# A recommender tower on one core: an early order for tiles 1 to 3, three scanned tables in place of four, and tile 1's block numbers from TensorE in place of a broadcast load

### Which function is being tuned?

```python
e = jnp.stack([tbl_0[ids[:, 0]], tbl_1[ids[:, 1]], ..., tbl_31[ids[:, 31]]], axis=1)  # 2048 x 32 x 64
s = jnp.sum(e, axis=-1)
z = s[:, ROW] * s[:, COL]                      # the 496 pairs i < j
h = jnp.concatenate([z, dense_ctx], axis=1)    # 512 wide
h = jnp.maximum(h @ W_top1 + b_top1, 0.0)      # 512 x 512
h = jnp.maximum(h @ W_top2 + b_top2, 0.0)      # 512 x 256
y = h @ W_top3                                 # 256 x 1
```

### What was edited?

The scanned tables become three, used from tiles 2, 3 and 4 on, so the tiles take 18, 18, 16, 14, 12, 12, 12 and 12 gathers, or 114, and 27 pieces are loaded and summed. For the steps in which tiles 1 to 3 are formed, all engines get an order of their own (`early_step` on TensorE): the second layer of tile t and most lookups stand ahead of what needs the gathered rows of t+1, the first half of tile t+1's first layer is done before its second half is there, and the third layer is two matmuls instead of a weighing on VectorE. All pieces are summed within these three steps, in the places that PLAN gives. Tile 1's block numbers are spread by 24 matmuls and copied by ScalarE in 12 instructions; their broadcast load is dropped, and the second half of the first layer's weights is loaded earlier.

```diff
@@ -41,8 +41,10 @@
-SCANNED = GATHERED[:-5:-1]
-FIRST_TILE = [2, 2, 3, 6]
+SCANNED = GATHERED[:-4:-1]
+FIRST_TILE = [2, 3, 4]
+EARLY = 3
 NS = len(SCANNED)
 SCAN_ROWS = 99
 THIRDS, THIRD = 3, 33
@@ -50,7 +52,7 @@
 PIECES = 9
 PIECE_ROWS = SCAN_ROWS // PIECES
 KEY_STEP = 128
-PLAN = {0: (8, 2, 4), 1: (4, 2, 4), 2: (3, 0, 0), 3: (0, 0, 4), 4: (2, 0, 3)}
+PLAN = [(0, 7, 2, 0), (3, 2, 2, 2), (4, 3, 2, 0)]
 SCANS = [sum(first <= t for first in FIRST_TILE) for t in range(TILES)]
 GATHERS = [(NG - n) * TILE_CHUNKS for n in SCANS]
@@ -100,11 +102,9 @@
 LOOK_ORDER = [(t, False, i) for t in range(2) for i in range(LOOKS)]
-for step in range(TILES):
-    if step + 1 < TILES:
-        LOOK_ORDER += [(step + 1, True, j) for j in range(scan_banks(step + 1))]
-    if step + 2 < TILES:
-        LOOK_ORDER += [(step + 2, False, i) for i in range(LOOKS)]
+for step in range(TILES - 1):
+    LOOK_ORDER += [(step + 1, True, j) for j in range(scan_banks(step + 1))]
+    LOOK_ORDER += [(step + 2, False, i) for i in range(LOOKS if step + 2 < TILES else 0)]
 LOOK_NUMBER = {look: n for n, look in enumerate(LOOK_ORDER)}
...
@@ -386,9 +387,8 @@
             sp.dma_start(ones_sb[:, :], ones.bitcast(bf16)).then_inc(const_in, 16)
             load_first_weights(0)
             load_dense(0)
+            load_first_weights(1)
             sp.wait_ge(blocks_stored, 32)
-            load_blocks(1)
-            load_first_weights(1)
             load_rows(1)
             sp.dma_start(b1_sb[:, :], b1).then_inc(bias_in, 16)
             sp.dma_start(b2_sb[:, :], b2).then_inc(bias_in, 16)
@@ -405,11 +405,11 @@
                          ).then_inc(keys_stored, 16)
             sp.wait_ge(tables_split, LOOKS)
             load_scanned(0)
-            load_scanned(1)
             sp.wait_ge(keys_stored, 32)
             load_keys(2)
             sp.wait_ge(onehot_built, 1)
             load_blocks(3)
+            load_scanned(1)
             for t in range(TILES):
                 if t + 3 < TILES:
                     sp.wait_ge(row_picked, LOOK_NUMBER[t + 1, False, LOOKS - 1] + 1)
@@ -467,6 +467,14 @@
                 act.activation(pack_of(onehot[:, 0, :, :].rearrange("p s n -> p (s n)"), q, 1), distance[:, q % 2, :, :],
                                ACT.Relu, bias=one_of_p, scale=-1.0).then_inc(act_onehot_built, 1)
+            def copy_blocks(q):
+                for j in range(2):
+                    act.wait_ge(blocks_spread, 2 * (PACKS + q) + j + 1)
+                    act.activation(pack_of(block_all[:, 1, :], q, 1)[:, 2 * j:2 * j + 2, :],
+                                   ps_spread[q % 2][j][:, :].rearrange("p (g n) -> p g n", g=2), ACT.Copy
+                                   ).then_inc(blocks_copied, 1)
             def copy_rows(i):
                 act.wait_ge(rows_spread, i + 1)
                 act.activation(row_all[:, 0, 2 * i:2 * i + 2, :].rearrange("p q n -> p (q n)"), ps_rows[i][:, :], ACT.Copy
@@ -506,14 +514,26 @@
                 first_onehot(2 * i)
                 first_onehot(2 * i + 1)
                 copy_rows(i)
+            for q in range(PACKS):
+                copy_blocks(q)
             copy_sums(1, small_sums)
             copy_right(0, 0)
             copy_sums(2, other_sums)
             copy_right(0, 1)
             act.wait_ge(bias_in, 32)
-            for t in range(TILES - 2):
+            for t in range(EARLY):
                 first_units(t, 0)
-                if t >= 1:
+                first_units(t, 1)
+                copy_sums(2 * t + 3, small_sums)
+                copy_right(t + 1, 0)
+                second_units(t, 0)
+                second_units(t, 1)
+                copy_results(t, t + 1)
+                copy_sums(2 * t + 4, other_sums)
+                copy_right(t + 1, 1)
+            for t in range(EARLY, TILES - 2):
+                first_units(t, 0)
+                if t > EARLY:
                     copy_results(t - 1, t)
                 first_units(t, 1)
                 copy_sums(2 * t + 3, small_sums)
...
@@ -586,7 +606,10 @@
             def build_onehot(t):
                 b = t % 2
-                dve.wait_ge(broadcast_in[b], (t + b) // 2 * 32)
+                if t == 1:
+                    dve.wait_ge(blocks_copied, 2 * PACKS)
+                else:
+                    dve.wait_ge(broadcast_in[b], t // 2 * 32)
                 dve.tensor_scalar(onehot[:, b, :, :].rearrange("p s n -> p (s n)"), block_all[:, b, :], block_of_p, None,
                                   ALU.is_equal).then_inc(onehot_built, 1)
@@ -677,9 +700,9 @@
             summed = [0]
-            def sum_pieces(t, place):
-                for _ in range(PLAN[t][place] if t in PLAN else 0):
+            def sum_pieces(count):
+                for _ in range(count):
                     s, k = divmod(summed[0], PIECES)
                     sum_scanned(s, k)
                     summed[0] += 1
...
@@ -758,24 +782,37 @@
             pick_rows(1, 0)
             pick_rows(1, 1)
             pick_rows(1, 2)
-            for t in range(TILES - 2):
+            for t in range(EARLY):
+                onehot_at, gather_at, split_at, end_at = PLAN[t]
                 build_onehot(t + 2)
-                if t >= 1:
-                    weigh_units(t - 1)
                 if SCANS[t + 1]:
                     build_scan_onehot(t + 1)
-                sum_pieces(t, 0)
+                sum_pieces(onehot_at)
+                pick_scan_rows(t + 1)
+                pick_rows(t + 2, 0)
+                pick_rows(t + 2, 1)
+                multiply_pairs(t + 1, 0)
+                pick_rows(t + 2, 2)
+                sum_pieces(gather_at)
+                sum_gathered(t + 1, 0)
+                split_gathered(t + 1)
+                sum_pieces(split_at)
+                multiply_pairs(t + 1, 1)
+                sum_pieces(end_at)
+            for t in range(EARLY, TILES - 2):
+                build_onehot(t + 2)
+                if t > EARLY:
+                    weigh_units(t - 1)
+                build_scan_onehot(t + 1)
                 pick_scan_rows(t + 1)
                 sum_gathered(t + 1, 0)
                 split_gathered(t + 1)
-                sum_pieces(t, 1)
                 pick_rows(t + 2, 0)
                 pick_rows(t + 2, 1)
                 multiply_pairs(t + 1, 0)
                 pick_rows(t + 2, 2)
                 multiply_pairs(t + 1, 1)
-                sum_pieces(t, 2)
             t, b = LAST, 1
@@ -868,8 +905,17 @@
                                          sums_t[:, :], start=True, stop=True)
                 last.then_inc(pairs_in_psum, 1)
+            def third_layer_units(t):
+                if t >= 1:
+                    pe.wait_ge(y_copied, t)
+                for k in range(NT2):
+                    pe.wait_ge(h2_ready, t * NT2 + k + 1)
+                    last = pe.matmul(ps_y, W3_sb[:, k:k + 1], h2[:, k, :], start=(k == 0), stop=(k == NT2 - 1))
+                last.then_inc(y_in_psum, 1)
             def third_layer(t, ps=ps_y):
-                pe.wait_ge(h2_total_ready, t + 1)
+                pe.wait_ge(h2_total_ready, t + 1 - EARLY)
                 if t >= 1:
                     pe.wait_ge(y_copied, t)
                 pe.matmul(ps, one_of_p, h2_total[:, :], start=True, stop=True).then_inc(y_in_psum, 1)
@@ -888,8 +934,7 @@
                 wait_first_half(t)
                 for n in range(KT):
                     if n == KT - 1:
-                        if t >= 1:
-                            third_layer(t - 1)
+                        third_layer(t - 1)
                         look_up_scanned(t + 1)
                     first_layer_part(t, n, (0, 1))
                     if n == 0:
@@ -906,29 +951,63 @@
                                      start=(k == 0), stop=(k == KT - 1))
                 last.then_inc(h2_in_psum, 1)
+            def early_step(t):
+                pe.wait_ge(h1_ready, (t + 1) * KT)
+                look_up_scanned(t + 1)
+                sums_of_small(t + 1)
+                pe.wait_ge(onehot_built, t + 2)
+                look_up(t + 2, 0)
+                look_up(t + 2, 1)
+                pair_factors(t + 1, 0)
+                if t == 0:
+                    pe.wait_ge(weights_in, 32)
+                second_layer_part(t, 0)
+                look_up(t + 2, 2)
+                second_layer_part(t, 1)
+                wait_first_half(t + 1)
+                first_layer_part(t + 1, 0, (0, 1))
+                first_layer_part(t + 1, 1, (0, 1))
+                third_layer_units(t)
+                pe.wait_ge(y_copied, t + 1)
+                first_layer_part(t + 1, 2, (0, 1))
+                sums_of_others(t + 1)
+                pair_factors(t + 1, 1)
+                first_layer_part(t + 1, 3, (0, 1))
+                pe.wait_ge(z_ready, t * 3 + 6)
+                first_layer_part(t + 1, 0, (2, 3))
+                first_layer_part(t + 1, 1, (2, 3)).then_inc(h1_in_psum, 1)
+                first_layer_part(t + 1, 2, (2, 3))
```

(59 more changed lines are left out.)

### Where does the old version spend its time?

The page is one execution under the profiler, slowest core; times in us unless marked ns, Lnnn a source line. Parts: engine busy times, 40 slices in busy tenths (PEclk is TensorE's granted clock), DMA queues, the critical chain, the costliest instruction groups (busy, mean ns, idle before and its releaser), DMA issues.

```text
span 186.1 us, 2502 instructions
## 1 busy us (share of the span) xinstructions
PE 140.8 (76%) x906; PEld 105.7 (57%) x906; DVE 123.1 (66%) x220; ACT 57.4 (31%) x120; POOL 110.7 (60%) x110
## 2 busy tenths in 40 slices
PE   0843125996006991999749999998999899999795
PEld 0411013763004670868446787686777768779684
DVE  3799985568819799658974665699969656324000
ACT  3899402023000310042203322412431242242342
POOL 2778777878777787777877787788778300000000
PEclk9999999999755897599987999999999999999999
DMA  6999999999999999999994931780420100000000
GB/s 186 347 376 386 370 381 364 321 305 371 379 377 376 356 337 374 377 310 321 384 346 111 366 87 29 260 261 14 88 62 14 21 7 0 0 0 0 4 0 0
DMA packets 19984, 40.32 MB, mean 217 GB/s; under 512 B 4804, under 2 KB 8036, under 8 KB 19972
## 3 DMA queue, kind: packets, MB, share of 16 engines
q1 hardware_dynamic: 16256, 36.56, 57.2%
q0 software_dynamic: 3392, 3.48, 7.0%
q10 hardware_dynamic: 324, 0.13, 0.3%
HBM read 39.97 MB, written 0.18 MB: 216 GB/s over the span
## 4 chain that ended last, share of the span: by engine, by line
PE 50%; POOL 19%; DVE 16%; issue 7%; DMA 4%; ACT 3%
POOL gathered L452 19%; PE ps_h1b L879 10%; DVE scan_parts L667 8%; PE ps_h L905 8%; PE ps_h1a L879 6%; PE ps_look L836 4%; PE ps_s L905 4%; DMA gathered<-in_tbl,index 3%; DVE onehot L590 3%; PE ps_look L821 3%; PE ps_h1a L1021 2%; PE ps_left L867 2%; PE ps_s L844 2%; PE ps_right L867 1%; DMA index<-in_ids_rows 1%
## 5 line engine op out<-in xcount | busy, mean ns | idle before, releaser
L452 POOL DMA_INDIRECT gathered<-in_tbl,index x106 | 110.5, 1043 | 35.2 <-issue 32.0
L667 DVE TENSOR_REDUCE scan_parts<-rows 128x11 f32<-128x704 f32 x36 | 30.0, 878 | 1.4 <-DMA rows<-in_scan_tables 1.1
L879 PE MATMUL ps_h1b<-z,W_sb 128*128 128x256 f32 x104 | 28.6, 423 | 0.0
L608 DVE SCALAR_TENSOR_TENSOR picked<-row_all,ids_sb,ps_look 128x512 bf16<-128x512 uint8 x24 | 17.3, 745 | 13.7 <-PE ps_look L821 13.6
L879 PE MATMUL ps_h1a<-z,W_sb 128*128 128x256 f32 x104 | 24.8, 391 | 1.6 <-issue 1.5
L879 PEld LDWEIGHTS ps_h1b<-z,W_sb 128*128 128x128 f32 x104 | 22.1, 217 | 3.4
L879 PEld LDWEIGHTS ps_h1a<-z,W_sb 128*128 128x128 f32 x104 | 20.1, 195 | 5.0 <-issue 2.3
L821 PE MATMUL ps_look<-onehot,sum_parts 128*32 128x256 bf16 x192 | 9.2, 298 | 10.2 <-DVE sum_parts L585 10.2
L729 DVE TENSOR_REDUCE sum_parts<-rows 128x8 f32<-128x512 f32 (+1 forms) x23 | 15.9, 742 | 1.4 <-DMA rows<-in_small_tables 1.4
L905 PE MATMUL ps_h<-h,W_sb 128*128 128x256 f32 x56 | 15.6, 428 | 0.0
L836 PE MATMUL ps_look<-scan_onehot,scan_parts 128*99 128x256 bf16 x57 | 8.2, 293 | 8.4 <-DVE scan_parts L585 7.3
(11 more groups left out here) (110 smaller groups left out, 177.4 us busy)
## 6 DMA issues: line engine op xcount, KB each, us to landing
rows<-in_scan_tables SPq DMA_DIRECT2D x36, 352.0 KB, 13.1
block_all<-blocks_dram SPq DMA_DIRECT2D x14, 768.0 KB, 12.1
rows<-in_small_tables SPq DMA_DIRECT2D x11, 320.0 KB, 5.9
rows<-in_small_tables SPq DMA_DIRECT2D x12, 256.0 KB, 6.5
gathered<-in_tbl,index POOLq DMA_INDIRECT x106, 2.4
row_all<-row_dram SPq DMA_DIRECT2D x28, 48.0 KB
W_sb<-in_W SPq DMA_DIRECT2D x4, 256.0 KB, 13.4
keys_all<-keys_dram SPq DMA_DIRECT2D x3, 192.0 KB, 7.5
```

What stands on the lines that cost most here:

```text
L452: pool.indirect_dma_start(gathered[:, b, n, :], None, tables[GATHERED[f]], bass.IndirectOffsetOnAxis(index[:, t * TILE_CHUNKS + c, f:f + 1 ...
L608: dve.scalar_tensor_tensor(picked[:, b, 2 * i:2 * i + 2, :].rearrange("p q n -> p (q n)"), row_all[:, b, 2 * i:2 * i + 2, :].rearrange("p ...
L667: dve.tensor_reduce(scan_parts[:, s, first:first + PIECE_ROWS], scan_rows[s % 2][:, k * PIECE_ROWS * DIM:(k + 1) * PIECE_ROWS * DIM].rearr ...
L879: last = pe.matmul(ps_first(t, n), W1_sb[:, k, n * P:(n + 1) * P], z[:, t % 2, k, :], start=(k == 0), stop=(k == KT - 1))
```

### How fast was the old version?

| what | value |
|---|---|
| median of 3 runs | 188.06 us (187.5 to 188.81) |
| the profiled execution's own time, its span | 187.88 us, 186.1 us |
| busy: TensorE, VectorE, ScalarE, GpSimd | 140.8, 123.1, 57.4, 110.7 us |
| TensorE busy, 0 to 105 us / 105 to 186 us | 64.3 / 76.5 us |
| ScalarE busy, 20 to 30 us | 1.19 us |
| mean granted clock of TensorE | 0.936 of full speed; 0.50 in 50 to 60 us, 0.57 in 75 to 80 us, 0.66 in 95 to 100 us |
| DMA | 40.3 MB; near 375 GB/s and saturated until about 95 us, then mostly idle |
| gathers (line 452) | 106, mean 1043 ns busy each |
| pieces of scanned tables (line 667) | 36, mean 878 ns each; 352 KB each to load |
| block numbers of a tile (line 342) | 2 loads of 768 KB |
| chain of waits, by engine | TensorE 50%, GpSimd 19%, VectorE 16%, issue 7%, DMA 4%, ScalarE 3% |

### Faster or slower?

Change in run time: -4.0%.

The changed kernel took 180.66 us (median of 4 runs, 179.93 to 181.24) against 188.26 us before (187.5 to 188.81): a ratio of 0.9597, with a 95% interval of 0.9546 to 0.9648, or 7.6 us less. The profiled execution took 181.24 us, and its span is 179.4 us, 6.7 us shorter than that of before.

A forecast was written before the change was run, and what follows sets the result against it. Supplies, not TensorE, bound the kernel where the change acts, then GpSimd's gathers; the 6.6 us gained at tile 6's first layer comes off 188.1 us, giving 181.5 us, range 177.5 to 186.5.

The forecast's parts named there:

- held by supplies where the change acts: Early stretch: TensorE waits for tile 1's last gather until 55.58 us, and later table pieces stand on the chain.
- Tile 1's first layer would end near 67 us: TensorE, early steps: the early order lets tile 1's first layer end near 67 us.
- VectorE would no longer have two tables to sum before tile 2: VectorE ahead of tile 2: it no longer has to sum two tables there; no separate time given.
- What then sets the pace is GpSimd: GpSimd's gathers: one per 1.25 us, about 1.2 us more at one gather in each step, set the pace.
- The time of tile 4's last gather: GpSimd: tile 4 ends with gather 78 instead of 74, begun at 105.65 us and landing near 108.
- First layers of tiles 5 and 6 at 132 and 148.5 us: Last gathers land near 124.5 and 141 us; first layers follow at 132 and 148.5, about TensorE's pace of 16.5 us.
- Fewer lookups at the end: End of the kernel: three lookups fewer give perhaps 0.3 us.
- one us back for a cooler clock: Early steps: VectorE and a cooler TensorE clock may take one us back.
- sum of 6.6 us: Whole kernel: the gain at tile 6's first layer, which began at 155.09 us before, taken off 188.1 us.
- VectorE saves 7.9 us of pieces: VectorE: 9 of 36 table pieces removed, 878 ns each, so 7.9 us.
- the 1.5 MB of their broadcast load: Loads: tile 1's 1.5 MB broadcast is listed among the work removed, without a time.
- The strongest case against: Early steps: chained waits at half clock lose 4 us in each of three; tile 4 at 124, time 190; slower 0.08.

### Why was the prediction right in time and sign, and where one step failed?

The kernel went from 188.26 to 180.66 us, where the forecast said 181.5. The main cause of the 7.6 us: the early order pays because the scanned tables are spaced at the same time, so that only one is due at tile 2. The order moved the work that needs no gathered rows ahead of the wait for tile 1's gathers, so that TensorE was busy for 9.77 us between 44 and 58 us instead of 2.28, and tile 1's first layer ended at 66.7 us instead of 79.3. That lead is kept only if tile 2's lookups can follow at once; they began at 67.63 us instead of 74.36. With the tables alone the kernel took 185.19 us (3 us gained), with the order (and the spread blocks) alone 188.76 us (nothing gained), with both 180.66 us. Three tables of which two are due at tile 2 took 188.02 us in the new order, at an equal number of pieces: so with the pieces placed as in these kernels the deadline of the second table is enough to take the whole gain away, without more summing or loading. There TensorE stood still for 5.4 us ahead of tile 2's lookups, while VectorE summed seven pieces. More work costs too: with a fourth table, due only at tile 6, the kernel took 184.32 us, about half of the gain. Whether two tables due at tile 2 could do better with their pieces elsewhere is not shown.

- **The kernel was held by supplies where the change acts, and TensorE is nearly always busy from 106 us on: right.** Before, TensorE waited 11.7 us for tile 1's gathered rows and 7.3 us for sums of tables, and from 105 us to the end it was busy for 76.5 of 81 us; after, the two waits are 5.2 us and nothing.
- **Tile 1's first layer would end near 67 us, and VectorE would no longer have two tables to sum before tile 2: right.** The layer ended at 66.7 us, and the second point is the condition on which the whole gain hangs. The forecast listed it as one item among several and gave it no price.
- **"What then sets the pace is GpSimd": this step failed behind tile 2.** The forecast took tile 4's start from its last gather: that gather near 105.7 us, rows landed near 108, first layer at 115.5 us. Gather and first layer came at 106.97 and 116.89 us, 1.3 and 1.4 us late, but not by this link: VectorE took up the rows at 110.76 us with no wait for a gather, right behind the pick of the scanned lookups, and these had waited for the end of tile 3's first layer on TensorE. From those lookups, at 108.81 us, to the first layer of tile 4 TensorE ran without a wait, and on to that of tile 5, 15.44 us later. By the 2.42 us from the start of tile 5's last gather to its sum, tile 4's rows were there near 109.4 us (an estimate), 1.4 us ahead of VectorE. The two chains lay that close, which is why the sum came out. With four gathers of tile 2 left out, the later gathers came about 5 us earlier and the time fell by only 1.9 us, to 178.78 us; tile 4's first layer moved by 0.9 us.
- **The time of tile 4's last gather: 1.3 us too early.** The forecast took it from the same gather of the kernel before. But a gather that began while VectorE built a 128x6144 one-hot ended only 0.81 or 0.82 us after it, and took 2.1 to 2.4 us instead of 0.94; the fifth of these delays now fell just ahead of that gather, and before just behind it.
- **First layers of tiles 5 and 6 at 132 and 148.5 us, "about TensorE's own pace": right in number, with luck, as two misses cancel.** They started at 132.33 and 148.60 us. Tile 4 had started 1.4 us late, but the two steps from there took 31.7 us and not the 33 of the forecast, which used the pace of the kernel before. In the run with four gathers less both steps took 15.43 us, which is what TensorE needs there when nothing holds it. The kernel before took 32.8 us, with nine pieces of scanned tables still on VectorE in its late steps. With nine pieces put back there, in the new order with four tables (first used from tiles 2, 3, 4 and 6 on), the two steps took 34.5 us, as the pieces delay the weighing and the one-hot that TensorE waits for.
- **Fewer lookups at the end, "perhaps 0.3" us: right in size.** From the start of tile 6's first layer to the end of the span it is 30.8 us against 31.2 before. The forecast named these 0.3 us and one us back for a cooler clock, and put neither into its sum of 6.6 us.
- **VectorE saves 7.9 us of pieces: right in size.** The page after has 27 pieces of 875 ns for 36 of 878. But a saving on VectorE was not the gain as such: the kernel with three tables and two due at once has it too, and gains nothing.
- **Tile 1's block numbers:** the forecast named the 1.5 MB of their broadcast load without a price. With the load put back the kernel took 181.37 us, which can't be told from the 180.66 of the changed kernel. ScalarE's twelve copies ran from 21.2 to 27.2 us, in the idle time that the forecast gave them.
- **The strongest case against** (half clock in the gaps, 4 us lost in each early step) came true in part and without that loss: the granted clock was 0.65 between 58 and 67 us and 0.79 between 80 and 88 us, while TensorE's waits for gathered rows there were 3.2 and 2.0 us, and tile 4 started at 116.89 us and not at 124.

The chain of waits of the changed kernel names GpSimd for 59% of its span. With about 5 us taken off its gathers the time fell by 1.9 us, and then TensorE's own queue held it: a share on the chain is not what a faster engine would return.

### What carries over to other kernels?

Work brought forward into an engine's wait for a late supply was a gain here only because what comes right behind it was ready too; look up the next deadline in the queue before moving it, and measure the two parts of such a change in all combinations. Where the chain of waits runs through one engine, ask how far behind the second chain is: here the engine at 59% of the chain was worth 1.9 us of a 5 us advance. Work moved into an idle stretch of one engine, like the fourth table's pieces, can still stand ahead of a short step that another engine waits for.

### What did the hardware show?

A gather that starts while VectorE builds a one-hot waits for the end of the build. In the changed kernel all seven builds (1.81 to 1.83 us) met a gather that started 0.18 to 0.55 us after them, and each of these gathers ended 0.81 or 0.82 us after the build. Timeline of VectorE, then of GpSimd:

```profile
61.54 1.81 DVE L613 TENSOR_SCALAR onehot<-block_all,ids_sb 128x6144 bf16<-128x6144 bf16 x1
...
85.40 1.81 DVE L613 TENSOR_SCALAR onehot<-block_all,ids_sb 128x6144 bf16<-128x6144 bf16 x1
```

```profile
61.97 2.20 POOL L452 DMA_INDIRECT gathered<-in_tbl,index  x1 [0.30 <-issue]
...
85.69 2.34 POOL L452 DMA_INDIRECT gathered<-in_tbl,index  x1 [0.30 <-issue]
```

The gathers end at 64.17 and 88.03 us, the builds at 63.35 and 87.21. A gather that was already under way when the build began still ended behind it, but sooner: two of the seven in the kernel before started 0.19 and 0.49 us ahead of their builds and ended 0.12 us after them. The second of them, VectorE and then GpSimd:

```profile
125.02 1.81 DVE L590 TENSOR_SCALAR onehot<-block_all,ids_sb 128x6144 bf16<-128x6144 bf16 x1
```

```profile
124.53 2.42 POOL L452 DMA_INDIRECT gathered<-in_tbl,index  x1 [0.30 <-issue]
```

The Trainium skill's page "SBUF — State Buffer", section "SBUF: two separate sides", says that GpSimd cannot write the descriptors of its DMAs while VectorE runs an operation in a mode that takes both ports. The gathers here, which took 1.15 to 1.5 us more than their 0.94, agree with it, though no row shows in which mode the build ran.

Gathers landed later while the DMA engines were loaded. From the start of a tile's last gather to VectorE's sum that waited for it, the changed kernel took 5.80 us at tile 1 and 6.66 us at tile 2, while the engines moved 377 and 331 GB/s, and 2.42 and 2.36 us at tiles 5 and 6, while they moved 27 and 36 GB/s. The Trainium skill's page "DMA: Bandwidth & Descriptors", section "Queues, rings and completion order", has each DMA engine take packets from its queues in turn; the longer landings beside a saturated load queue are in line with it, and no run here separates that from other causes.
